# Weight loads, a PSUM copy and a deferred transpose in a two-layer transformer kernel

## The edit

Four edits. The queries' weights come in eight pieces of 128 columns into two slots that alternate. In the feed-forward layer ScalarE also copies the matmul's result from PSUM to a new SBUF tile, B0, and the later sum reads B0; the PSUM bank is released after the copy; the mask B4 becomes bfloat16. The router's transpose of one block of tokens is emitted after the next block's work. The down weights of a pair are loaded after the second expert's gate and up weights and no longer ahead of them.

```diff
-        def wload(wb, slot, dram_ap, ncols):
+        def wload(wb, slot, dram_ap, ncols, swidth=None):
             if ncols <= WSLOT:
-                off = slot * WSLOT
+                off = slot * (swidth or WSLOT)
...
-                    for ns in range(4):
-                        v_wl = wload(WBq, 0, wq[:, :, ns * 256:(ns + 1) * 256], 2048)
-                        for nsub in range(2):
-                            n128 = ns * 2 + nsub
+                    for n128 in range(8):
+                        v_wl = wload(WBq, n128 % 2,
+                                     wq[:, :, n128 * 128:(n128 + 1) * 128], 1024,
+                                     swidth=1024)
...
-                                wuse(WBq, 0, vt)
+                                wuse(WBq, n128 % 2, vt)
...
+                B0 = sb("B0f", [128, 2 * TQ], F32, st)
-                B4 = sb("B4f", [128, 2 * TQ], F32, st)
+                B4 = sb("B4f", [128, 2 * TQ], BF16, st)
...
                                 a_t = aop("activation", B1[:, qsl], pa[:, :],
                                           AF.Identity, scale=0.1, bias=thb,
                                           waits=((sT, vt), (sV, v_thb)))
+                                a_t = aop("activation", B0[:, qsl], pa[:, :],
+                                          AF.Copy, waits=())
+                                bs(pa, sA, a_t)
                                 vop("tensor_scalar", B4[:, qsl], B1[:, qsl],
                                     math.pi, None, ALU.is_ge, waits=((sA, a_t),))
...
                                 vv = vop("scalar_tensor_tensor", B2[:, qsl],
-                                         SINB[:, qsl], ecol, pa[:, :], ALU.mult,
+                                         SINB[:, qsl], ecol, B0[:, qsl], ALU.mult,
                                          ALU.add,
...
-                                bs(pa, sV, vv)
...
+                def emit_wtr(vvw, ttw):
+                    vtt = tr(PS[4][0:16, 0:128], WTOK[:, ttw * 16:(ttw + 1) * 16],
+                             CEYEF[:, :], waits=bw(PS[4]) + ((sV, vvw),))
+                    vwt = vop("tensor_copy", WT[0:16, ttw * 128:(ttw + 1) * 128],
+                              PS[4][0:16, 0:128], waits=((sT, vtt),))
+                    bs(PS[4], sV, vwt)
+                    return vwt
...
-                    vtt = tr(PS[4][0:16, 0:128], WTOK[:, tt * 16:(tt + 1) * 16],
-                             CEYEF[:, :], waits=bw(PS[4]) + ((sV, vv),))
-                    v_wt = vop("tensor_copy", WT[0:16, tt * 128:(tt + 1) * 128],
-                               PS[4][0:16, 0:128], waits=((sT, vtt),))
-                    bs(PS[4], sV, v_wt)
+                    if pend_w[0] is not None:
+                        v_wt = emit_wtr(*pend_w[0])
+                    pend_w[0] = (vv, tt)
+                if pend_w[0] is not None:
+                    v_wt = emit_wtr(*pend_w[0])
...
-                        if ei == 1:
-                            vd0 = wload(WBm, sdn, dram["we_d"][2 * pr].rearrange(
-                                "(h p) n -> p h n", p=128), WSLOT)
-                            vd1 = wload(WBm, sdn + 1,
-                                        dram["we_d"][2 * pr + 1].rearrange(
-                                            "(h p) n -> p h n", p=128), WSLOT)
...
                         v_wg = wload(WBm, sgu, ge, WSLOT)
                         v_wu = wload(WBm, sgu + 1, ue, WSLOT)
+                        if ei == 1:
+                            vd0 = wload(WBm, sdn, dram["we_d"][2 * pr].rearrange(
+                                "(h p) n -> p h n", p=128), WSLOT)
+                            vd1 = wload(WBm, sdn + 1,
+                                        dram["we_d"][2 * pr + 1].rearrange(
+                                            "(h p) n -> p h n", p=128), WSLOT)
```

More of the change, by code:

```diff
@@ L855, in attention @@
                     pidx = 0
-                    for ns in range(4):
-                        v_wl = wload(WBq, 0, wq[:, :, ns * 256:(ns + 1) * 256], 2048)
-                        for nsub in range(2):
-                            n128 = ns * 2 + nsub
+                    for n128 in range(8):
+                        v_wl = wload(WBq, n128 % 2,
+                                     wq[:, :, n128 * 128:(n128 + 1) * 128], 1024,
+                                     swidth=1024)
+                        if True:
                             for ti, tq in enumerate(hqs):
@@ L866, in attention @@
                                     vt = mm(pa[:, :],
-                                            WBq[:, c * 256 + nsub * 128:
-                                                c * 256 + nsub * 128 + 128],
+                                            WBq[:, (n128 % 2) * 1024 + c * 128:
+                                                (n128 % 2) * 1024 + c * 128 + 128],
                                             XBC(c)[:, tq * TQ:(tq + 1) * TQ],
@@ L1312, in moe @@
                 v_wt = 0
+                pend_w = [None]
+                def emit_wtr(vvw, ttw):
[5 more added lines that the diff above has]
+                    return vwt
                 for tt in range(16):
```

## What the kernel has to compute

```python
def _L0_ffn_ref(x, W1, b1, quantum_phases, quantum_weights_real, quantum_weights_imag, W2, b2):
    hidden = x @ W1 + b1                        # 1024 -> 4096
    imag = w_imag * jnp.sin(theta + hidden * 0.1)
    quantum_phase = jnp.cos(theta) * w_real + jnp.sin(theta) * w_imag
    act = relu(hidden + quantum_phase * imag * 0.1)
    return act @ W2 + b2                        # 4096 -> 1024

def _L1_ffn_ref(x, Wg, We_gate, We_up, We_down, Ws_gate, Ws_up, Ws_down, Wsg):
    gates = softmax(xt @ Wg.T)                  # 16 experts
    scores, inds = top_k(gates, 2); scores = scores / sum(scores)
    y_e = (silu(xt @ We_gate[e]) * (xt @ We_up[e])) @ We_down[e]
    y = sum of scores * y_e over the two chosen experts
    return y + sigmoid(xt @ Wsg.T) * shared_expert(xt)

x = layernorm(x + _L0_attn_ref(x)); x = layernorm(x + _L0_ffn_ref(x))
x = layernorm(x + _L1_attn_ref(x)); x = layernorm(x + _L1_ffn_ref(x))
```

## Baseline

| what | value |
|---|---|
| time, median of 2 runs | 7652.56 us (7517.14 to 7787.99) |
| the profiled execution's own time | 7503.85 us |
| its span, slowest core | 7502.3 us |
| TensorE matmul busy | 4713.9 us (63%) |
| VectorE busy | 2764.6 us (37%) |
| ScalarE busy | 2008.0 us (27%) |
| mean granted TensorE clock, slowest core | 0.776 |
| the chain that ended last | PE 51%, DVE 23%, ACT 10%, DMA 8%, issue 6% |

### One profiled run, no edit

One profiled execution on the slowest core, in us unless ns is written; L12 is line 12 of the kernel. 1 busy time (PEld: TensorE's weight loads), 2 busy tenths in 40 slices (PEclk: granted clock), 3 DMA queues, 4 the chain that ended last, 5 costly groups with the idle time before them and its releaser, 6 DMA issues.

```text
span 7502.3 us, 64745 instructions; the slowest of 8 cores (7438.3 to 7502.3 us)
## 1 busy us (share of the span) xinstructions
PE 4713.9 (63%) x17489; PEld 1736.4 (23%) x17489; DVE 2764.6 (37%) x4355; ACT 2008.0 (27%) x3047; POOL 142.9 (2%) x154
## 2 busy tenths in 40 slices
PE   1555777873255757254445676852888888888672
PEld 0211222221011313011111122210333333333230
DVE  2514422224555353455423332245333333332114
ACT  2223344542333132221133455521001111101012
POOL 0000000000000000000000000000000000000000
PEclk8777888986566858665667788875999999999885
DMA  1110000000011414000010000000222222122331
GB/s 49 23 17 12 3 9 9 1 7 5 12 23 23 56 23 45 6 12 6 0 14 12 12 1 9 1 12 12 34 34 34 34 34 31 26 34 34 54 48 45
DMA packets 202988, 160.85 MB, mean 21 GB/s; under 512 B 72873, under 2 KB 192214, under 8 KB 200598
## 3 DMA queue, kind: packets, MB, share of 16 engines
q0 software_dynamic: 199040, 138.91, 13.3%
q1 hardware_dynamic: 3606, 17.79, 0.7%
HBM read 287.21 MB, written 8.39 MB: 39 GB/s over the span
## 4 chain that ended last, share of the span: by engine, by line
PE 51%; DVE 23%; ACT 10%; DMA 8%; issue 6%; DVEq 1%; SPq 0%; ACTq 0%; POOL 0%; POOLq 0%
PE ps L305 36%; PE ps L301 15%; DVE SMALLF L323 5%; ACT SQR L332 3%; DMA WBm<-we_u 3%; DVE B1f L323 2%; DMA WBq<-w_qkv 2%; DVE FQR L323 2%; DVE B4f L323 1%; DVE SCpa L323 1%; DVE B2f L323 1%; DMA WBm<-ws_u 1%; ACT HID L332 1%; ACT B1f L332 1%; DVE X L323 1%
## 5 line engine op out<-in xcount | busy, mean ns | idle before, releaser
L305 PE MATMUL ps<-XB,WBm 128*128 128x512 bf16 x4480 | 1115.7, 391 | 216.5 <-DMA WBm<-we_g 130.1
L305 PE MATMUL ps<-PT,ARV 128*64 128x512 bf16 (+2 forms) x1152 | 486.0, 422 | 392.0 <-DVE XB L323 269.0
L332 ACT ACTIVATE SGR<-ps 128x512 bf16<-128x512 f32 x320 | 191.1, 597 | 1737.6 <-PE ps L301 1084.5
L305 PEld LDWEIGHTS ps<-XB,WBm 128*128 128x128 bf16 x4480 | 445.0, 100 | 786.6 <-issue 288.5
L305 PE MATMUL ps<-XB,WBf 128*128 128x512 bf16 x896 | 358.1, 568 | 369.1 <-DVE B2f L323 314.3
L305 PE MATMUL ps<-HPAIR,WBm 128*128 128x512 bf16 x2272 | 545.7, 383 | 65.0 <-DMA WBm<-ws_d 65.0
L332 ACT ACTIVATE PT<-ps,BIASC 128x512 bf16<-128x512 f32 (+3 forms) x640 | 399.0, 623 | 493.9 <-PE ps L301 358.2
L323 DVE TENSOR_TENSOR ps<-ps,CTRI 128x128 f32<-128x128 f32 x512 | 153.1, 299 | 1017.6 <-PE ps L301 989.3
L332 ACT ACTIVATE PT<-ps,BIA 128x512 bf16<-128x512 f32 (+3 forms) x640 | 399.0, 623 | 395.3 <-PE ps L301 227.3
L301 PE MATMUL ps<-PT,CONES 128*128 128x512 bf16 (+3 forms) x1280 | 496.1, 388 | 0.0
L323 DVE RECIPROCAL SMALLF<-ps 64x512 f32<-64x512 f32 x128 | 429.5, 3355 | 65.5 <-PE ps L301 49.8
(11 more groups left out here) (224 smaller groups left out, 5032.7 us busy)
## 6 DMA issues: line engine op xcount, KB each, us to landing
WBf<-w_ff POOLq DMA_DIRECT2D x32, 1024.0 KB, 9.7
WBq<-w_qkv POOLq DMA_DIRECT2D x32, 512.0 KB, 5.6
WBm<-we_g POOLq DMA_DIRECT2D x16, 1024.0 KB, 15.4
WBm<-we_u POOLq DMA_DIRECT2D x16, 1024.0 KB, 19.4
WBm<-we_d POOLq DMA_DIRECT2D x16, 1024.0 KB, 12.3
X<-x SPq DMA_DIRECT2D x1, 8192.0 KB, 34.8
WBkv<-w_qkv POOLq DMA_DIRECT2D x8, 1024.0 KB, 8.7
WBm<-ws_g POOLq DMA_DIRECT2D x8, 1024.0 KB, 9.6
```

What stands on the lines that cost most here:

```text
L305: E.matmul(o, l, r, start=a, stop=b, tile_position=t))
L332: getattr(E, nm)(*a, **k).then_inc(sA.h, 1))
```

## Timing with the edit

The edit saved 2.3% of the run time.

The changed kernel takes 0.977 of the time of the kernel before, with a 95% interval of 0.974 to 0.980: a gain of 2.0 to 2.6%. All executions together have a median of 7382.74 us (7332.04 to 7484.04) against 7562.66 us (7510.66 to 7820.44).

The account below looks back on a forecast made before the run. The prediction took weight loads to bound attention's queries, queued loads to stall the experts, and a serial ScalarE-VectorE chain the feed-forward layer: 130 + 150 + 7 - 90 = 197 us off 7503.85 us, about 7305 us, range 7230 to 7410 us.

Parts of the forecast that it names:

- The experts' order: Pairs of experts: second expert's weights land during the first expert, removing 130.1 us exposed, plus 20 us by estimate: minus 150 us.
- a higher clock: Experts' matmuls: without the gaps they should also keep the higher clock, 20 us off by estimate.
- The query loads: Attention's queries: with two half-size buffers, loads run beside the other buffer's matmuls, removing most of 171.6 us waits: minus 130 us.
- The step that failed: Query loads: half a load takes 3.5 to 4.5 us beside eight matmuls of about 4 us; at most 1 to 2 us exposed.
- The copy in the feed-forward layer: Feed-forward layer: the copy to SBUF stands inside the serial ScalarE-VectorE chain, about 0.7 us over 128 tiles: plus 90 us.
- The earlier release of the PSUM bank: Feed-forward layer: buys nothing, since the first matmuls are bound by the serial chain and not by TensorE.
- The bfloat16 mask: Feed-forward layer's mask: nothing expected of it.
- The router's deferred transpose: Router: removes most of a 0.63 us wait of VectorE in 16 turns: minus 7 us.
- The way to end slower: Feed-forward layer: different function tables for copy and sine cost 328 us more, about 7635 us; slower by over 2%: chance 0.03.

## Afterwards

### Why the prediction was right, and where a term was off

The prediction was 7305 us, 2.6% less; the ratio measured is 0.977 and the profiled span 165 us shorter, where the sum said 197 us. The main cause of the gain is in the pairs of experts: the second expert's weights no longer wait in one queue behind down weights that can't be loaded yet. With that order alone the stage took 1452.4 us on one core, against 1581.5 us before on the same core, and TensorE waited 0 us for experts' weights there, against 120.7 us. On the slowest core the stage lost 143.8 us.

- The experts' order, forecast at minus 150 us, came out at minus 144 us, but its parts were wrong, and that the sum came so close is luck: 12 us too little for the waits and 18 us too much for the clock nearly cancel. The forecast took 130 us of waits for gate weights and added 20 us for a higher clock. The waits were 142 us, as the up weights' 12.2 us stood in the same row and were left out; the clock gave little, as the mean of the matmuls in question was 391 ns before and 392 ns after, and TensorE's busy time in the stage fell by 1.5 us on the slowest core and by at most 16 us on another. Holding the loads back to the old time, with the new order, brought 63 us of 129 us back: the gap was nearly half late issue, the rest the down weights' 1 MB transfers ahead in the queue.
- The query loads, forecast at minus 130 us, gave 101 us in their stretches (338.4 to 237.2 us), and the two attentions as a whole 54 and 53 us. This is the term that was mis-sized. The step that failed: half a load would land behind the other slot's eight matmuls "at 0.51 us each about 4 us", so that at most 1 to 2 us per pair of tiles stay exposed. The load did land in 4.5 us, at the end of the range. But the eight matmuls took 1.9 us once TensorE was no longer stopped for 6 us at a time, and hid less of it: in the first query block 3.7 us per pair of tiles stayed exposed. Of 171.6 us of load waits 74 us are left, and 23 us of waits for a PSUM bank came out from under the old ones. With the query loads alone, on another core, load waits fell from 172.8 to 72.2 us and the same 23 us of bank waits came in. The higher clock that the forecast expected in the experts came here: the query matmuls' busy time fell from 168.9 to 137.8 us, 31 us that no term of the sum had.
- The copy in the feed-forward layer, forecast at plus 90 us, cost 88 us: the period per tile went from 5.89 to 6.58 us, over 128 tiles. With VectorE waiting for the first activation, and the copy kept, the period was 5.91 us again. The earlier release of the PSUM bank bought nothing, as forecast: with it, and the copy out of the chain, the period was no shorter than before, and TensorE's first matmuls of the layer waited for the chain either way, 314.3 us before and 375.9 us after. The bfloat16 mask changed no duration: 427 ns for the comparison and 692 ns for the wrap, as before. Reading SBUF in place of PSUM didn't help either, 751 ns against 747 ns.
- The router's deferred transpose, forecast at minus 7 us, gave 6.7 us.
- The way to end slower, exchanges of function tables between copy and sine, did not come: 26 table loads in both kernels.

The errors thus share a sign in the two gains: of the 32 us by which the sum fell short, 22 us are the attentions', 6 us the experts' and 4 us came in the last stretch, whose cause no run here shows. The time stayed inside the range of 7230 to 7410 us.

### What to carry to other kernels

In a queue whose issues wait in order, put a load whose slot is still in use behind those whose slots are free; look for an issue line with a long idle time followed at once by other loads. On an engine that bounds a serial chain, ask of each added operation which semaphore value the next engine waits for: the same copy cost 90 us in the chain and 4 us beside it, on the same core. When sizing an overlap, take the duration of the covering work as it will be after the waits are gone.

### What was not expected of the hardware

Halving a load from 512 to 256 KB as written (1024 to 512 KB as read, with a cast from float32) took only 1.1 us off its landing time, 5.6 to 4.5 us; two such points leave 3.4 us that the size doesn't touch. The queue's packets went from 199040 to 232320, 33280 more for 32 loads more, so a load of either size is about 1040 packets, and these 3.4 us can be a cost of the packets as well as a fixed one; no run here separates the two. The Trainium skill ("DMA: Bandwidth & Descriptors", section "Anatomy of one DMA — SWDGE (gpsimd) path") gives a fit of 2.0 us plus the bytes over 436e3 per us. By it, as an estimate, half a megabyte less read saves 1.2 us, near the 1.1 us here, and a quarter of a megabyte less written 0.6 us; its fixed part of 2.0 us is lower than the 3.4 us of these rows.

The granted clock in the first query block rose from 0.67 to 0.93 when waits of about 6.4 us for the weights became waits of 0.7 to 3.3 us: with the short ones TensorE stayed at the 2.4 GHz level (1.00 from 490 to 509 us), with the long ones it fell back to 1.2 GHz behind each (0.50 from 496.1 to 499.0 us, after a wait of 6.35 us). That shortened the matmuls, and shorter matmuls hide less of the next load, so part of the gain went into waiting.
